# First stage with the norms taken behind the products; feed forward in steps of four tiles

## The chip, the cores and the metric

The kernel runs on one core of a Trainium2 chip. Five engines work side by side, each in the order of its own queue: TensorE (PE, with its weight loads PEld), VectorE (DVE), ScalarE (ACT), GpSimd (POOL) and SyncE (SP), which here only issues transfers. They wait for each other on semaphores. The metric is the device time of one execution in microseconds (us), as the median of the runs; a profile of one more execution gives the trace.

## The reference, cut to what matters

Four layers are run one after the other over 4,096 rows of 256 numbers in float32, each as `x = x + attention(layernorm(x))` and `x = x + feed_forward(layernorm(x))`. Two of the parts are changed.

The first is layer 0's attention and the routing behind it. The keys and values are 64 rows of context for each of 4 batches:

```python
logits = einsum('bqd,bkd->bqk', layernorm(x), ctx) / sqrt(256)
logits = where(mask < -1.0, mask, logits)
x = x + softmax(logits) @ ctx
feat = layernorm(x)                               # the input of the experts' part
norm = layernorm(feat) * ln_g + ln_b              # scale and shift of layer 0's experts
scores = norm @ centroids.T                       # 8 experts; each takes 512 rows
```

The experts' part of layer 0 reads `norm` and its result is added to `feat`, and that to `x`.

The second is the end of layer 2's attention block, with the norm that opens its next part:

```python
y = layernorm(x + attention) * g2 + b2
ff = relu(y @ lin1 + lin1_b) @ lin2 + lin2_b      # 256 to 1,024 to 256
x = x + layernorm(y + ff) * g3 + b3
xn = layernorm(layernorm(x)) * gamma + beta       # and max|xn| over all rows
```

## The kernel before, in words

The rows lie in SBUF as 32 tiles of 128 rows by 256 columns. The program is a row of stages with a barrier between them: `context_attention` (the first stage, tiles named `ca_`), `assigned_experts` (`ae_`), attention, experts and attention of layers 1 and 2, `feed_forward` (`ff_`), `quantised_product` (`qp_`) and layer 3 (`ge_`).

In a stage each engine has a list of steps, each with a lag, written by hand. `run_lagged` walks the tiles in pairs, and with lag 4 a step handles tile t-4 in the turn in which a step of lag 0 handles tile t. Within a turn the steps run in the order of the list, and an engine that waits in one step holds up all the steps behind it. `flat` (already there, L423) does the same tile by tile.

A norm is made by the class `Norm`: two instructions on VectorE find mean and variance (L112, L114), two on GpSimd add the epsilon and raise to the power -0.5 (L119, L122), and one on VectorE applies it (L127). The class `Flip` transposes a tile with two TensorE transposes (L141) and ScalarE copies it from PSUM (L146).

**First stage.** Per tile three norms: of x before the logits (L127 into `ca_h`), of the sum (into `rows`), and of that norm again (`ca_n`), which GpSimd scales and shifts (L273, L275), which is stored for the experts (L363, and a transfer to DRAM per four tiles, L251), transposed and multiplied with the centroids (L414). ScalarE copies both transposed tiles and the attention weights. SyncE issues all loads first, then waits for them and raises `tiles_loaded` for VectorE.

**Feed forward.** Per tile TensorE makes 8 pieces of the hidden layer (16 matmuls of 128 columns, L1788), of which ScalarE passes four (L1770) and VectorE four (L1687) through the relu, and then 8 products of 256 columns that sum to the result (L1798). A matmul in float32 stands in the trace as two records. Around it four norms are taken per tile (before, of y+ff, of the new x, and of that again). The order on TensorE:

```python
over_tiles(pe, lambda u: run_lagged(u, [(2, hidden), (1, turn), (3, project)]), 3)
```

`assigned_experts` is not rebuilt, but it works in the shape that the feed forward is to have: 512 rows at once, hidden pieces of 512 columns (L1052), ScalarE alone for the activation, and four sums side by side in two PSUM banks (L1062).

## Time before, and how to read the profile

| | us |
|---|---|
| median of three runs | 2269.39 (2268.57 to 2273.99) |
| profiled execution, its own time | 2279.7 |
| span of its trace | 2278.0 |
| first stage, from 0 to the first issue of the next | 209.4 |
| feed forward, from its first norm to the next stage | 1326.25 to 1610.44 |
| busy over the span: TensorE / VectorE / GpSimd / ScalarE | 1971.2 / 1295.6 / 1028.6 / 708.9 |

The span runs from the first to the last instruction of the trace; 1.7 us of the execution lie around it. Busy time is the sum of the instructions of an engine, and a long share of it over the whole program says little about one stage, so each changed stage is read by itself. In a timeline a row gives the start, the length, the engine, the line of the kernel, the operation with the tiles that it writes and reads, and how many records are merged (`x4`). The note in brackets says how long the engine sat idle before it and what released it.

### The profile page before, as it was taken

How to read it: one execution, taken by the hardware profiler on the slowest of the kernel's cores; microseconds unless marked ns; L12 is line 12 of the kernel's file. 1: busy time of each engine (PE TensorE's matmuls, PEld its weight loads, DVE VectorE, ACT ScalarE, POOL GpSimd, SP SyncE). 2: the span in 40 equal slices, each digit the busy share in tenths (PEclk: the TensorE clock that was granted, in tenths of full speed). 3: DMA queues.
4: the chain of work that ended last, by engine and by line, in shares of the span. 5: the costliest groups of instructions: out<-in, count | busy, mean ns of one | idle time of the engine just before them, and what ended most of it. 6: DMA issues, size and time to landing. Idle time of an engine off the chain costs nothing. (4 is left out here: it accounts for less than half of the span.)

```text
span 2278.0 us, 35312 instructions
## 1 busy us (share of the span) xinstructions
PE 1971.2 (87%) x11838; PEld 1488.6 (65%) x11838; DVE 1295.6 (57%) x3474; ACT 708.9 (31%) x1624; POOL 1028.6 (45%) x1768
## 2 busy tenths in 40 slices
PE   5884499995999869999799989997479997999995
PEld 3552266664888859999678878887168884344442
DVE  5885777503777440000289848998767762454452
ACT  1331122221555612222144521111135542333341
POOL 4885133432333534444178738999212210124335
PEclk9999999997999579999899999999569996999998
DMA  7002032321000258888400000000000000112111
GB/s 269 29 20 106 10 116 68 114 70 33 22 25 8 75 223 324 327 327 332 153 26 27 9 1 1 1 1 1 1 1 2 2 1 9 38 29 49 37 32 44
DMA packets 57984, 168.57 MB, mean 74 GB/s; under 512 B 10125, under 2 KB 36237, under 8 KB 45069
## 3 DMA queue, kind: packets, MB, share of 16 engines
q0 software_dynamic: 18048, 100.42, 12.0%
q1 hardware_dynamic: 39758, 65.90, 9.2%
q8 instruction: 98, 1.61, 0.3%
q14 instruction: 80, 0.66, 0.1%
HBM read 144.27 MB, written 22.02 MB: 73 GB/s over the span
## 5 line engine op out<-in xcount | busy, mean ns | idle before, releaser
L1506 DVE COPY e_res<-banks 128x256 f32<-128x256 f32 x39 | 16.6, 425 | 270.9 <-PE banks L1468 270.9
L567 PEld LDWEIGHTS banks<-h_vbd,h_pT 128*128 128x128 f32 x1280 | 152.8, 191 | 21.8 <-ACT h_pT L710 20.1
L567 PE MATMUL banks<-h_vbd,h_pT 128*128 128x34 f32 (+1 forms) x1280 | 158.1, 277 | 1.5 <-ACT h_pT L710 1.5
L119 POOL TENSOR_TENSOR h_ln_rstd<-h_ln_mv,eps 128x1 f32<-128x1 f32 x64 | 12.1, 190 | 316.3 <-DVE h_ln_mv L114 316.3
L1460 PEld LDWEIGHTS banks<-e_rowsT,e_w 128*128 128x128 f32 x1248 | 147.3, 194 | 6.4 <-DMA e_w<-in_w2b 4.5
L1460 PE MATMUL banks<-e_rowsT,e_w 128*128 128x128 f32 x1248 | 147.6, 277 | 4.1 <-DMA e_w<-in_w2b 4.1
L1468 PE MATMUL banks<-e_w,e_hid 128*128 128x256 f32 x624 | 147.4, 379 | 0.0
L1062 PE MATMUL banks<-ae_w,ae_hid 128*128 128x256 f32 x512 | 123.9, 385 | 0.0
L1788 PEld LDWEIGHTS banks<-ff_hT,sec 128*128 128x128 f32 x1024 | 120.7, 194 | 4.2 <-issue 1.8
L1788 PE MATMUL banks<-ff_hT,sec 128*128 128x128 f32 x1024 | 121.2, 277 | 2.1 <-ACT ff_hid L1770 1.6
L1052 PE MATMUL banks<-ae_rowsT,ae_w 128*128 128x512 f32 x256 | 122.0, 605 | 0.8 <-ACT ae_rowsT L970 0.8
L1468 PEld LDWEIGHTS banks<-e_w,e_hid 128*128 128x128 f32 x624 | 112.6, 190 | 12.1
L146 ACT ACTIVATE h_hT<-banks 128x256 f32<-128x256 f32 x96 | 36.9, 384 | 254.6 <-PE banks L141 254.6
L1798 PE MATMUL banks<-sec,ff_hid 128*128 128x256 f32 x512 | 115.6, 379 | 0.0
L1062 PEld LDWEIGHTS banks<-ae_w,ae_hid 128*128 128x128 f32 x512 | 93.4, 190 | 22.5 <-issue 12.3
L656 DVE TENSOR_REDUCE h_mx<-banks 128x16 f32<-128x1024 f32 (+1 forms) x96 | 100.2, 1044 | 8.7 <-PE banks L545 8.6
L1798 PEld LDWEIGHTS banks<-sec,ff_hid 128*128 128x128 f32 x512 | 94.9, 190 | 11.6
L660 DVE TENSOR_TENSOR h_p<-banks,h_mx 128x1024 f32<-128x1024 f32 (+1 forms) x96 | 100.5, 1047 | 3.3
L710 ACT ACTIVATE h_pT<-banks 128x512 f32<-128x512 f32 x160 | 95.6, 597 | 15.2 <-PE banks L556 15.2
L556 PE MATMUL banks<-sec,h_p 128*128 128x128 f32 x640 | 98.8, 278 | 1.4 <-ACT h_pT L710 1.1
L1495 ACT ACTIVATE e_hid<-banks 128x512 f32<-128x512 f32 x78 | 46.6, 597 | 171.6 <-PE banks L1460 171.6
L975 ACT ACTIVATE ae_hid<-banks,sec 128x512 f32<-128x512 f32 x64 | 44.0, 687 | 165.4 <-PE banks L1052 165.4
(424 smaller groups left out, 4795.5 us busy)
## 6 DMA issues: line engine op xcount, KB each, us to landing
e_w<-in_w1b POOLq DMA_DIRECT2D x39, 1024.0 KB, 5.6
e_w<-in_w2b POOLq DMA_DIRECT2D x39, 1024.0 KB, 7.7
ae_w<-in_w1a SPq DMA_DIRECT2D x8, 1024.0 KB, 5.2
ae_w<-in_w2a SPq DMA_DIRECT2D x8, 1024.0 KB, 7.5
h_got<-expert_results SPq DMA_DIRECT2D x64, 128.0 KB, 2.0
ge_spread<-gates SPq DMA_DIRECT2D x16, 512.0 KB, 6.5
x<-in_x SPq DMA_DIRECT2D x8, 512.0 KB, 6.3
normed_rows<-rows SPq DMA_DIRECT2D x8, 512.0 KB
```

Source lines behind the costliest of these rows:

```text
L556: last = nc.tensor.transpose(p_bank[:, j * P:(j + 1) * P], p[:, at:at + P], ident)
L567: last = nc.tensor.matmul(mix_bank[:, j * W:(j + 1) * W], pT[:, at:at + P], v4[:, t // TPB, j, :], start=True, stop=True)
L656: nc.vector.tensor_reduce(mx[:, :].rearrange("p (g h) -> p g h", g=G), by_head, AX, ALU.max).then_inc(shifted, 1)
L660: nc.vector.tensor_tensor(p[:, q * WIDE:(q + 1) * WIDE].rearrange("p (g h j) -> p g h j", g=G, j=KEYS), by_head, mx[:, :].rearrange("p (g ...
L710: nc.scalar.activation(pT[:, at:at + 512], p_bank[:, :], ACT.Copy).then_inc(p_copied, 1)
L1052: last = nc.tensor.matmul(ps[3 + f % 3][:, :], w1s[:, at:at + P], rowsT[:, c * SHARE:(c + 1) * SHARE], start=(c == 0), stop=(c == DC - 1))
L1062: last = nc.tensor.matmul(ps[6 + a // 2][:, a % 2 * D:(a % 2 + 1) * D], hid[:, f * SHARE + a * P:f * SHARE + (a + 1) * P], w2s[:, (g * FC ...
L1460: last = nc.tensor.matmul(ps[1 + (t * BLOCKS + j) % 3][:, f % PER * P:(f % PER + 1) * P], w1s[:, at:at + P], rowsT[:, q * D + c * P:q * D ...
L1468: last = nc.tensor.matmul(ps[4 + q][:, 0:D], hid[:, f * P:(f + 1) * P], w2s[:, at:at + D], start=(f == 0), stop=(f == FC - 1))
L1495: nc.scalar.activation(hid[:, j * HALF:(j + 1) * HALF], ps[1 + (t * BLOCKS + j) % 3][:, :], ACT.Gelu).then_inc(hid_set, 1)
L1788: last = nc.tensor.matmul(ps[1 + half][:, j * P:(j + 1) * P], lin1[:, c, f * P:(f + 1) * P], hT[:, q * D + c * P:q * D + (c + 1) * P], sta ...
L1798: last = nc.tensor.matmul(ps[3 + q][:, 0:D], hid[:, q * F + f * P:q * F + (f + 1) * P], lin2[:, f, :], start=(f == 0), stop=(f == FC - 1))
```

## The change

**First stage.** The logits are taken from x itself: x is transposed as loaded, and multiplied with keys whose mean over the 256 columns has been taken off and which are scaled by 1/16 (`columns`, made once by `centre`). The factor of the norm is multiplied into the 64 logits of a row. Eight more columns beside the keys give each row's products with the weighted, centred centroids; eight more beside the values (`mixture`) give the same for what attention adds; VectorE adds the two, and multiplies all scores by the second norm's factor at the stage's end. Norm of the sum and norm of that norm are found from one mean and variance (`find_sum_factors`); ScalarE writes both results (`keep`): `rows` without scale and shift, and x. The experts' scale and shift are applied by ScalarE where `assigned_experts` copies the gathered rows. SyncE loads 512 single numbers for them (`affine0`) ahead of x, and raises no counter of tiles. The order of the steps stands in the diff.

**Feed forward.** Eight steps of four tiles. Hidden pieces have 512 columns, ScalarE passes all of them, and also applies the norm before (`normalise`) and the scale and shift of the transposed copy (`copy`). VectorE multiplies and adds the later norms with four `scalar_tensor_tensor` a tile. `z` and `hT` lie in a part of `sec2` that is free by then. In layer 2's attention one more load brings `affine2`.

```diff
                 sp.dma_start(k.sec0[:, :], k.d_sec0).then_inc(k.loaded0, 16)
+                with nc.allow_non_contiguous_dma(reason="512 numbers, one a partition"):
+                    sp.dma_start(k.affine0[:, :], k.d_rows[0:2 * D].rearrange("(j p) -> p j", p=P)).then_inc(affine_loaded, 16)
...
+                    load(c)
...
+                def find_sum_factors(t, q, _):
+                    mean, var = sum_mv[:, 2 * t:2 * t + 1], sum_mv[:, 2 * t + 1:2 * t + 2]
+                    pool.wait_ge(sum_stats, t * 2 + 2)
+                    nc.gpsimd.tensor_scalar(both3[:, 0, t:t + 1], var, LN_EPS, None, ALU.add).then_inc(sum_factors, 1)
+                    nc.gpsimd.tensor_scalar(both3[:, 1, t:t + 1], var, 1.0 + LN_EPS, LN_EPS ** 2, ALU.mult, ALU.add).then_inc(sum_factors, 1)
+                    pool.wait_ge(sum_factors, t * 3 + 2)
+                    nc.gpsimd.tensor_tensor(both3[:, :, t:t + 1], both3[:, :, t:t + 1], k.neghalf.unsqueeze(1).to_broadcast([P, 2, 1]),
+                                            ALU.pow).then_inc(sum_factors, 1)
+                    pool.wait_ge(sum_factors, t * 3 + 3)
+                    nc.gpsimd.tensor_scalar(less3[:, :, t:t + 1], both3[:, :, t:t + 1], mean, -1.0, ALU.mult, ALU.mult).then_inc(sum_set, 1)
+                    nc.gpsimd.tensor_scalar(grow[:, t:t + 1], both3[:, 0, t:t + 1], 1.0, None, ALU.add).then_inc(sum_set, 1)
+                flat([(5, find_sum_factors), (0, find_factor)])
...
+                    if t % EACH == 0:
+                        c = t // EACH
+                        dve.wait_ge(chunk_loaded[c], 32)
...
+                    nc.vector.bn_stats(st[:, 6 * q:6 * q + 6], x[:, cols(t)]).then_inc(stats_done, 1)
+                    dve.wait_ge(stats_done, t * 2 + 1)
+                    nc.vector.bn_aggr(mv[:, 2 * t:2 * t + 2], st[:, 6 * q:6 * q + 6]).then_inc(stats_done, 1)
                 def soften(t, q, _):
...
                     dve.wait_ge(scored, t + 1)
+                    dve.wait_ge(factor_set, t + 1)
+                    nc.vector.tensor_scalar(s, ps[2 + q][:, 0:KEYS], rstd[:, t:t + 1], None, ALU.mult).then_inc(soft, 1)
+                    at_least(dve, score_set, t - 3)
+                    nc.vector.tensor_copy(rated[:, r * EXPERTS:(r + 1) * EXPERTS], ps[2 + q][:, KEYS:BESIDE]).then_inc(soft, 1)
+                    dve.wait_ge(soft, t * SOFT + 1)
+                    dve.wait_ge(mask_tested, t // EACH + 1)
+                    nc.vector.copy_predicated(s, use_mask[:, at:at + KEYS], mask[:, cols(t, KEYS)]).then_inc(soft, 1)
                     dve.wait_ge(soft, t * SOFT + 3)
                     nc.vector.tensor_reduce(negmax[:, q:q + 1], s, AX, ALU.max, negate=True).then_inc(soft, 1)
...
                 def add(t, q, _):
+                    r = t % 4
+                    nc.vector.tensor_tensor(x[:, cols(t)], ps[6 + q][:, 0:D], x[:, cols(t)], ALU.add).then_inc(added, 1)
+                    dve.wait_ge(soft, t * SOFT + 2)
+                    nc.vector.tensor_tensor(by_expert[:, :, t:t + 1], ps[6 + q][:, D:MIXED].unsqueeze(2),
+                                            rated[:, r * EXPERTS:(r + 1) * EXPERTS].unsqueeze(2), ALU.add).then_inc(score_set, 1)
+                    dve.wait_ge(added, t + 1)
+                    nc.vector.bn_stats(sum_st[:, 6 * q:6 * q + 6], x[:, cols(t)]).then_inc(sum_stats, 1)
+                    dve.wait_ge(sum_stats, t * 2 + 1)
+                    nc.vector.bn_aggr(sum_mv[:, 2 * t:2 * t + 2], sum_st[:, 6 * q:6 * q + 6]).then_inc(sum_stats, 1)
...
+                flat([(3, weigh), (2, soften), (0, stats), (4, add)])
...
+                nc.vector.tensor_tensor(by_expert, by_expert, both3[:, 1:2, :].to_broadcast([P, EXPERTS, TILES]), ALU.mult).then_inc(score_set, 1)
...
+                def copy(t, q, _):
+                    act.wait_ge(turned, t + 1)
                     at_least(act, scored, t - 1)
+                    nc.scalar.activation(xT[:, q * D:(q + 1) * D], ps[q][:, 0:D], ACT.Copy).then_inc(copied, 1)
...
                 def keep(t, q, _):
+                    act.wait_ge(sum_set, t * 2 + 2)
+                    nc.scalar.activation(rows[:, cols(t)], x[:, cols(t)], ACT.Identity, scale=both3[:, 1, t:t + 1],
+                                         bias=less3[:, 1, t:t + 1]).then_inc(kept, 1)
+                    act.wait_ge(kept, t + 1)
+                    nc.scalar.activation(x[:, cols(t)], x[:, cols(t)], ACT.Identity, scale=grow[:, t:t + 1],
+                                         bias=less3[:, 0, t:t + 1]).then_inc(grown, 1)
+                flat([(1, copy), (3, copy_attention), (2, exponential), (5, keep)])
...
                 def score(t, q, _):
+                    pe.wait_ge(copied, t + 1)
+                    at_least(pe, soft, (t - 2) * SOFT + 2)
                     for c in range(DC):
+                        last = nc.tensor.matmul(ps[2 + q][:, 0:BESIDE], xT[:, q * D + c * P:q * D + (c + 1) * P], columns4[:, c, t // TPB, :],
                                                 start=(c == 0), stop=(c == DC - 1))
                     last.then_inc(scored, 1)
...
+                    nc.tensor.matmul(ps[6 + q][:, 0:MIXED], attnT[:, q * P:(q + 1) * P], mixture3[:, t // TPB, :],
                                      start=True, stop=True).then_inc(mixed, 1)
+                flat([(1, score), (3, turn_attention), (0, turn), (3, mix)])
...
-                    nc.scalar.activation(rowsT[:, c * SHARE:(c + 1) * SHARE], turn_bank[:, :], ACT.Copy).then_inc(copied, 1)
+                    nc.scalar.activation(rowsT[:, c * SHARE:(c + 1) * SHARE], turn_bank[:, :], ACT.Identity,
+                                         scale=k.affine0[:, c:c + 1], bias=k.affine0[:, DC + c:DC + c + 1]).then_inc(copied, 1)
...
+        def result_bank(s, a):
+            return ps[4 + a][:, 0:D] if s == STEPS - 1 else ps[4 + 2 * (s % 2) + a // 2][:, a % 2 * D:(a % 2 + 1) * D]
...
+                def add_norm(t, q, _):
...
+                    nc.vector.scalar_tensor_tensor(part, y[:, cols(t)], mean(post_mv, t), row("g3"), ALU.subtract,
+                                                   ALU.mult).then_inc(gained, 1)
+                    dve.wait_ge(gained, t + 1)
+                    dve.wait_ge(post_set, t + 1)
+                    dve.wait_ge(shifted, t + 1)
+                    nc.vector.scalar_tensor_tensor(x[:, cols(t)], part, one(post_rstd, t), x[:, cols(t)], ALU.mult,
+                                                   ALU.add).then_inc(x_set, 1)
...
+                flat([(AHEAD + 5, add_norm), (AHEAD + 4, add), (0, stats), (AHEAD + 6, norm_of_norm)])
...
+                flat([(AHEAD + 4, find_post_factor), (0, find_factor), (AHEAD + 5, find_sum_factor), (1, scale), (AHEAD, shift)])
...
+                def normalise(t):
+                    act.wait_ge(factor_set, t + 1)
+                    at_least(act, turned, t - RING + 1)
+                    at_least(act, scaled, (t - RING + 1) * 2)
+                    nc.scalar.activation(of_ring(z, t), y[:, cols(t)], ACT.Identity, scale=one(rstd, t),
+                                         bias=one(offset, t)).then_inc(z_set, 1)
...
+                for at in range(1 - AHEAD, TILES):
+                    s, i = at // N, at % N
+                    if at >= 0:
+                        hidden(s, 2 * i)
+                    if 0 <= at + AHEAD - 1 < TILES:
+                        normalise(at + AHEAD - 1)
+                    if at >= 0:
+                        hidden(s, 2 * i + 1)
+                    if 0 <= at + AHEAD - 2 < TILES:
+                        copy(at + AHEAD - 2)
...
+                def hidden(s, f):
+                    if f == 0:
+                        pe.wait_ge(copied, (s + 1) * N * DC)
+                    at_least(pe, hid_set, s * FC + f - 2 if f > 2 else s * FC)
+                    for c in range(DC):
...
+                def sums(s, f):
+                    pe.wait_ge(hid_set, s * FC + f + 1)
+                    if f == 0:
...
+                    for a in range(N):
+                        last = nc.tensor.matmul(result_bank(s, a), hid[:, f * WIDE + a * P:f * WIDE + (a + 1) * P], lin2[:, f, :],
+                                                start=(f == 0 and a % 2 == 0), stop=(f == FC - 1), skip_group_check=True)
...
+                for t in range(N):
+                    turn(t)
+                for s in range(STEPS - 1):
+                    hidden(s, 0)
+                    hidden(s, 1)
                     for f in range(FC):
+                        sums(s, f)
+                        if f + 2 < FC:
+                            hidden(s, f + 2)
+                        if f % 2 == 0:
+                            turn((s + 1) * N + f // 2)
+                s = STEPS - 1
+                for f in range(FC):
+                    hidden(s, f)
```

## Rows read from the trace of the kernel before

**Rows 1.** Busy time by stretch: PE, PEld, DVE, ACT, POOL, clock, DMA share, GB/s

```profile
150.00:185.00 35.00, 28.95 (x93) 18.69 (x92) 29.07 (x97) 11.59 (x44) 27.95 (x59) 1.00 0.09 31
...
1345.10:1570.00 224.90, 211.84 (x1435) 195.85 (x1433) 194.82 (x540) 39.71 (x140) 198.15 (x370) 1.00 0.00 1
...
1584.80:1610.50 25.70, 0.00 (x0) 0.00 (x0) 17.08 (x46) 0.00 (x0) 22.53 (x43) 0.60 0.00 1
```

**Rows 2.** Timeline of the first stage: start, length, engine, line

```profile
34.95 1.22 PE L403 MATMUL banks<-sec,ca_attnT 64*128 64x256 f32 x2
...
36.10 0.69 PE L141 MATMUL banks<-sec,ca_h 128*128 128x128 f32 x2
36.37 0.23 PEld L389 LDWEIGHTS banks<-sec,ca_attn 128*128 128x128 f32 x1
...
36.88 0.38 ACT L146 ACTIVATE ca_hT<-banks 128x256 f32<-128x256 f32 x1 [2.54 <-PE banks L141]
37.16 0.26 ACT L352 ACTIVATE ca_attnT<-banks 64x128 f32<-64x128 f32 x1
...
37.32 1.11 PE L395 MATMUL banks<-sec,ca_hT 128*128 128x64 f32 x4 [0.32 <-ACT ca_hT L146]
...
37.56 0.19 ACT L357 ACTIVATION_READ_ACCUMULATOR ca_prob<-ca_logit,ca_negmax 128x1 f32 x1
...
38.36 1.22 PE L403 MATMUL banks<-sec,ca_attnT 64*128 64x256 f32 x2
...
147.55 1.11 PE L395 MATMUL banks<-sec,ca_hT 128*128 128x64 f32 x4 [0.32 <-ACT ca_hT L146]
...
153.04 1.11 PE L395 MATMUL banks<-sec,ca_hT 128*128 128x64 f32 x4 [0.32 <-ACT ca_hT L146]
```

**Rows 3.** Timeline at the first stage's start and end

```profile
6.63 0.23 DVE L289 CAST ident<-sec 128x128 bf16<-128x128 f32 x1 [5.38 <-DMA sec<-in_sec]
...
18.72 0.43 DVE L112 BATCH_NORM_STATS2 ca_ln_st<-x 128x6 f32<-128x256 f32 x1 [11.86 <-SPq L242]
...
205.08 0.41 ACT L363 ACTIVATE rows<-ca_n 128x256 f32<-128x256 f32 x1
...
209.41 0.35 SPq L791 DMA_DIRECT2D ae_w<-in_w1a  x1
```

**Rows 4.** Single lines: times in ns, min/median/max

```profile
L1349 ACT ACTIVATE r_rows<-x,r_offset,r_rstd x32: 589/599/601, 755.9 to 793.4; 128x256 f32<-128x256 f32 x32
...
L2409 POOL TENSOR_TENSOR ge_post_rstd<-ge_post_rstd,neghalf x8: 1017/1017/1017, 2009.3 to 2263.3; 128x4 f32<-128x4 f32 x8
...
L1166 DVE SCALAR_TENSOR_TENSOR x<-h_got,gate,x x32: 471/950/954, 1130.4 to 1288.2; 128x256 f32<-128x256 f32 x32
```

**Rows 5.** Two matmul lines: times in ns, min/median/max

```profile
L403 PE MATMUL banks<-sec,ca_attnT x64: 631/710/792, 31.5 to 189.7; 64*128 64x256 f32 x64
...
L1798 PE MATMUL banks<-sec,ff_hid x512: 379/379/382, 1342.1 to 1584.4; 128*128 128x256 f32 x171
```

**Rows 6.** Timeline of PE where the experts run in steps of four tiles

```profile
355.89 1.97 PE L1062 MATMUL banks<-ae_w,ae_hid 128*128 128x256 f32 x8
357.70 1.88 PE L1052 MATMUL banks<-ae_rowsT,ae_w 128*128 128x512 f32 x4
...
359.44 0.64 PE L1041 MATMUL banks<-sec,ae_rows 128*128 128x128 f32 x4
359.92 1.89 PE L1062 MATMUL banks<-ae_w,ae_hid 128*128 128x256 f32 x8
```

**Rows 7.** Timeline: first norm and first products of the feed forward, next stage

```profile
1326.25 0.43 DVE L112 BATCH_NORM_STATS2 ff_pre_st<-y 128x6 f32<-128x256 f32 x1 [0.90 <-PEq L162]
...
1331.06 5.31 PE L1788 MATMUL banks<-ff_hT,sec 128*128 128x128 f32 x32 [0.47 <-ACT ff_hT L146]
...
1610.44 0.19 DVE L1872 TENSOR_REDUCE qp_topT<-peak 128x1 f32<-128x32 f32 x1 [0.83 <-PEq L162]
```

**Rows 8.** Group of VectorE in the feed forward: busy, mean ns

```profile
L127 DVE TENSOR_SCALAR y<-x,ff_outer_mv,ff_outer_rstd 128x256 f32<-128x256 f32 x32 | 25.4, 793 | 4.1 <-POOL ff_outer_rstd L122 4.1
```

More of the change, by code:

```diff
@@ new lines, in _ @@
+                for c in range(DC):
+                    last = nc.tensor.matmul(ps[2][:, 0:B * KEYS], k.ones[:, :], ctxT[:, c, :, 0:KEYS], start=(c == 0), stop=(c == DC - 1))
+                last.then_inc(summed, 1)
+                pe.wait_ge(affine_loaded, 16)
+                for c in range(DC):
+                    nc.tensor.matmul(ps[4][:, EXPERTS:2 * EXPERTS], shift[:, c:c + 1].to_broadcast([P, P]), centroids[:, c, :],
+                                     start=(c == 0), stop=(c == DC - 1))
@@ new lines, in _ @@
+                pe.wait_ge(centred, DC)
+                for c in range(DC):
+                    last = nc.tensor.matmul(ps[4][:, 0:EXPERTS], k.ones[:, :], weighted3[:, c, :], start=(c == 0), stop=(c == DC - 1))
+                last.then_inc(summed, 1)
+                pe.wait_ge(centred, 2 * DC)
+                for b in range(B):
+                    for c in range(DC):
+                        last = nc.tensor.matmul(ps[5][0:KEYS, b * EXPERTS:(b + 1) * EXPERTS], ctxT[:, c, b, 0:KEYS], central3[:, c, :],
+                                                start=(c == 0), stop=(c == DC - 1))
@@ L391, in score, with turn @@
+                last.then_inc(summed, 1)
+                def turn(t, q, _):
+                    if t % EACH == 0:
+                        pe.wait_ge(chunk_loaded[t // EACH], 32)
+                    at_least(pe, copied, t - 1)
+                    for c in range(DC):
+                        last = nc.tensor.transpose(ps[q][:, c * P:(c + 1) * P], x[:, t * D + c * P:t * D + (c + 1) * P], k.ident)
+                    last.then_inc(turned, 1)
                 def score(t, q, _):
-                    pe.wait_ge(flip.copied, t + 1)
@@ L1673, in _ @@
             def _(dve):
+                nc.vector.tensor_tensor(after[:, :], row("b2"), row("lin2_b"), ALU.add).then_inc(after_set, 1)
                 def stats(t, q, _):
[L1675 to L1689 removed]
@@ L1773, in _, with copy @@
-                over_tiles(act, lambda u: run_lagged(u, [(1, copy), (2, hidden)]), 2)
+                def normalise(t):
[4 more added lines that the diff above has]
+                                         bias=one(offset, t)).then_inc(z_set, 1)
+                def copy(t):
+                    s, a = t // N, t % N
+                    act.wait_ge(turned, t + 1)
+                    at_least(act, hid_made, (s - 1) * FC)
+                    for c in range(DC):
+                        at = (s % 2 * DC + c) * WIDE + a * P
+                        nc.scalar.activation(hT[:, at:at + P], ps[0][:, c * P:(c + 1) * P], ACT.Identity, scale=gain2[:, c:c + 1],
+                                             bias=shift2[:, c:c + 1]).then_inc(copied, 1)
@@ L1793, in project, with turn @@
[L1793 to L1798 removed]
+                def turn(t):
+                    pe.wait_ge(z_set, t + 1)
+                    at_least(pe, copied, t * DC)
+                    for c in range(DC):
+                        last = nc.tensor.transpose(ps[0][:, c * P:(c + 1) * P], of_ring(z, t)[:, c * P:(c + 1) * P], k.ident)
+                    last.then_inc(turned, 1)
@@ L1799, in project @@
+                pe.wait_ge(hid_set, STEPS * FC)
+                pe.wait_ge(added, s * N)
+                for a in range(N):
+                    for f in range(FC):
+                        last = nc.tensor.matmul(result_bank(s, a), hid[:, f * WIDE + a * P:f * WIDE + (a + 1) * P], lin2[:, f, :],
                                                 start=(f == 0), stop=(f == FC - 1))
-                    last.then_inc(projected, 1)
-                over_tiles(pe, lambda u: run_lagged(u, [(2, hidden), (1, turn), (3, project)]), 3)
+                    last.then_inc(res_made, 1)
```

475 lines of the change are left out of this document (221 added, 254 removed).

## The prediction, made before the change was run

> **What bounds the kernel now.** I read the page's groups first, to see which stages the two changed ones are, then the windows by stretch, because busy shares over the whole span say nothing about one stage, and last the timeline where a stage starts and ends.
>
> The first stage lasts 209.4 us [rows 3]. It has two parts. For 18.7 us VectorE has no tile: its statistics begin when SyncE, which must issue all its loads before it counts the first as arrived, lets it go, after an idle stretch of 11.86 us [rows 3]. After that a tile costs 3.41 us early, while only the attention steps run, and then, all steps joined, 5.49 us (L403 stands at 34.95 and 38.36, later L395 at 147.55 and 153.04) [rows 2]. In the window from 150 to 185 TensorE is busy for 28.95 of 35 us and VectorE for 29.07, GpSimd for 27.95, ScalarE for 11.59 [rows 1]. No one engine is full: the reader is to see a loop. TensorE's queue is in order, and a score waits for ScalarE's copy of the transposed tile, which waits for the transposes.
>
> TensorE is also slow here. A product of 256 columns has a median of 710 ns in this stage and 379 ns in the feed forward [rows 5]. The clock column shows 1.00 in both [rows 1], so I go by durations: nearly a factor of two is that between the two levels, 1.2 and 2.4 GHz, and this stage runs at the lower.
>
> The feed forward lasts 284.2 us [rows 7]. In its steady window TensorE is busy for 211.84 of 224.90 us with 1435 records, and VectorE for 194.82 and GpSimd for 198.15 [rows 1]. A tile has 50 records of TensorE (two for each of 24 products, two transposes), so the window holds 28 tiles and a part of one, 8.03 us each by 28: 7.57 of TensorE, 6.96 of VectorE, 7.08 of GpSimd. The last product starts at 1584.4 [rows 5], and in the 25.7 us after it only VectorE and GpSimd work [rows 1].
>
> **First stage, its start.** Statistics of tile 0 now wait for chunk 0 alone, but stand behind `centre`, and that behind `sec0`, which is there at 6.63 [rows 3], and `affine0`, which is issued behind it. The chain of `centre` is four rounds between TensorE and VectorE and twelve small VectorE instructions; at VectorE's mean here of 29.07/97 = .30 [rows 1] these are 3.7, and the rounds at .8 each 3.2. I take 7, so 13.8, bounds 12 to 19 (512 transfers of four bytes may land late). The first attention copy then comes some 5.7 later, at 19.5.
>
> **First stage, spacing.** Removed per tile: TensorE's second pair of transposes and the products with the centroids; three wide norms, one statistics pair and the mask test of each tile on VectorE; three wide passes and one power on GpSimd. What is left of each queue alone: TensorE a score (37.32 to 38.36: 1.04), a mix (34.95 to 36.10: 1.15), two transposes .69 and that of the attention .42, overlapping by .2 (36.10, 36.58) [rows 2], 3.2 in all. VectorE 29.07/35 × 5.49 = 4.56 before, less three norms at .47, the least of a wide pass with two operands [rows 4], less one .43 [rows 3], plus two small ones at .25: 3.2. GpSimd has 7 instructions at its mean of 27.95/59 = .47: 3.3; with both powers at 1.02, the price on 4 columns [rows 4], 4.4. ScalarE: .38 + .26 + .40 + two passes at .599, the price of a wide pass with scale and bias per row [rows 4]: 2.2.
>
> But ScalarE's order closes a loop: `keep` for tile t-5 stands ahead of the copy of the next turned tile, and with it everything that TensorE does next hangs on it. Around the loop: copy of the turned tile until the score starts .44 (36.88 to 37.32); the score 1.04; attention's transposition until the copy starts .70 (weights from 36.37, copy from 37.16, .79, of which ScalarE spends some .1 on the copy before); that copy and the exponential with its read-out .50 (37.16 to 37.66) [rows 2]; two passes of `keep` 1.15 (.599 each, less some overlap) [rows 4]. Sum 3.83 us per tile. It lies above every queue's own sum, so it sets the pace; the ends are 3.15 (only TensorE's queue counts) and 4.5 (GpSimd at its upper price).
>
> **First stage, sum.** 19.5 + 31 × 3.83 = 138.2. The first two turns have no `keep` (2 × 1.15) and the last two no score (1.9): −4.2. Behind the last copy of attention come mix 1.3, add and statistics 1.4, factors 2.0, the first `keep` .66, and store and barrier 3.9: I read that from the last `keep` starting at 205.08 and ending .41 later, to the next stage's issue at 209.41 [rows 3]. Together 9.3. The next stage starts at 143.3 instead of 209.4: **−66 us**. With the spacing at 3.15 it is −87, at 4.5 −45.
>
> Early in the stage, at a spacing of 3.41, the products have the same low durations as later (631 to 792 ns from 31.5 to 189.7) [rows 2, 5]. A tile then had 768 columns of products in its records (4 × 64, 2 × 256), 225 per us; afterwards it has 816 (4 × 72, 2 × 264) in 3.83, 213. No more work per time than where the level was low gives no reason for it to rise, so I keep the low durations. The Trainium skill, "TensorE: Matmul & The Clock Gate", section "Part 4: PE-mode transpose", says that transposes do not count as busy time for the clock in the way other products do. By it the change, which lowers the share of transposes, could lift the clock; the products alone then would need half their time and the sum would be that of case B. The rows cannot part the two.
>
> **Experts' part of layer 0.** ScalarE's two copies of 512 columns per expert get scale and bias. They lie behind eight result records, 1.81 us from start to next start [rows 6], against a copy that grows by a tenth: 0. Stores and gathers are as before. The Trainium skill, "ScalarE: Activation LUTs", section "Table sets: the hidden batching unit", says identity is in every table set, so that no reload falls in beside the Gelu. No row here shows identity beside Gelu; case E is the other way.
>
> **Feed forward, its start.** Before, from the first statistics (1326.25) to the first product (1331.06) were 4.81 us [rows 7], through the same stations. Now TensorE needs four tiles turned. Each further tile has five GpSimd instructions at 198.15/370 = .54 [rows 1], 2.6: 4.81 + 3 × 2.6 = 12.4, and ScalarE's normalisation of a fifth tile ahead of the fourth copy .3: 1339. The early products run at the lower level: 32 records took 5.31 [rows 7], and four records of four times the columns take 1.74 later [rows 6], 3.5 for a tile's, so +2 once.
>
> **Feed forward, steps.** The experts' stage has the same shape: 1.81 per eight result records, 1.74 per hidden piece, .48 to the next line for four transposes (359.44 to 359.92), .24 for two [rows 6]. A step: 8 × (1.74 + 1.81) + 4 × .24 = 29.4, or 7.34 per tile, if nothing holds TensorE up. The others must fit. VectorE: 6.96, less four relus at its mean of 194.82/540 = .36 [rows 1], less four norms at .793 [rows 8], plus four two-operand passes at .471 to .954 [rows 4]: 4.2 to 6.2. GpSimd loses three wide passes from 7.08. ScalarE gets eight pieces of 512 columns per four tiles (at most 1.2 each by the 256-column pass of .6: 2.4 per tile), one normalisation .6 and two half copies .7: 3.7. All stay below 7.34, and a relu has another piece's 1.74 + 1.81 to hide in. So seven steps are 205.8.
>
> **Feed forward, its end.** Last step: 8 hidden pieces 13.9, the last relu .9, 32 products 14.5. Behind the last product one and a fraction of a tile remain on VectorE: before, 46 instructions took 17.08 of 25.7 [rows 1]; I take 22 by .37 and two waits for GpSimd, 10. That is 39, and .8 to the barrier's end. 1339 + 2 + 205.8 + 39 + .8 = 1586.6 against 1610.44 [rows 7]: **−24 us**. Ends: −28 if the tail is 6; −5 if VectorE's two-operand passes all take .95 and GpSimd's waits are added, so that it runs at TensorE's pace and its backlog is left behind.
>
> **Loads.** 512 numbers for layer 2 are one transfer more ahead of the gathered arrivals: 0 to +1.
>
> **Sum.** −66 − 24 = −90 against the profiled execution's own 2279.7: 2189.7. That execution lies 10.3 above the median of three, 2269.39; I take the same distance for the new kernel: **2179**.
>
> **Rivals.**
> *B, the first stage runs at 3.15.* Either `keep` is done before the loop comes to it (its factors are a turn old), or the clock rises. For it: the early 3.41, when ScalarE had no `keep`. Against: the serial order of ScalarE's list. 31 × .68 = 21 less: 2158.
> *C, GpSimd sets 4.5.* Its power is then 1.02 also on two columns [rows 4]. 31 × .67 = 21 more: 2200.
> *D, the feed forward gains nothing steady.* VectorE's two-operand passes take .95 instead of .471, their median and least [rows 4], and its waits for GpSimd in order bring a turn back to 8. +21: 2200.
> *E, the table is reloaded* at each change between Gelu and identity, of which there are 16 in the experts' part, at an estimated 1.3: +20, 2200.
> *F, the first stage's spacing stays* at 5.49, the change does not do what it says: only the start is won. 31 × 1.65 = 51 more: 2230, with the earlier end taken by the store 2246.
> *G, slower than before.* All steps of a tile follow each other, since four lists are now walked tile by tile with shorter lags: transposition .7, copy .44, score 1.04, softening 1.2, exponential .5, weighing .5, transposition and copy .96, mix 1.15, add and statistics 1.4, factors 2.0, both `keep` 1.15, about 11 us. The stage decides the sign from a spacing of 3.83 + 90/31 = 6.7 on, when it would be 2269. At 9 it is 2340. Against: the lags put five tiles in flight, and a score waits for nothing of its own tile but the copy.
>
> **How the numbers follow.** Forecast .55 (own range 2165 to 2195), B .15, C .14, D .08, E .03, F .03, G .02. The range 2150 to 2208 takes in B, C, D, E and the bounds of the start of each stage; F and G and some mishaps stay outside. Within 0.3% (6.8 us), about what a measurement of this kernel can tell from no change, is 2263 to 2276; no case lies there, so .01 for combinations; slower .02, faster .97.
>
> **What would show it.** In the profile after: the first statistics at 12 to 19; the score line's starts 3.8 apart in the middle of the stage, and the idle time of TensorE there put down to ScalarE's copy; score and mix records still at the low durations; the next stage's first issue near 143. In the feed forward no idle time of TensorE inside a step, 29.4 from step to step, the last product about 11 us before the next stage. A score whose start follows VectorE or GpSimd, or products of 256 columns at 379 ns in the first stage, would make it wrong.

## The result, and the profile after

The changed kernel takes 2162.78 us (median of 4 runs, 2159.1 to 2166.05), against 2270.77 for the kernel before (4 runs): ratio 0.9523, 95% interval 0.9501 to 0.9544, 108 us less. Forecast were 2179 and a range of 2150 to 2208.

Stage by stage, from first instruction to first instruction in the two traces:

| | before | after | change | forecast |
|---|---|---|---|---|
| first stage | 209.41 | 130.55 | −78.9 | −66 |
| experts' part of layer 0 | 326.8 | 327.5 | +.7 | 0 |
| feed forward | 284.19 | 252.26 | −31.9 | −24 |
| all the rest | 1457.6 | 1449.1 | −8.5 | 0 |
| span | 2278.0 | 2159.4 | −118.6 | −90 |

The rest is unchanged code, but for one more small load in layer 2. Its 8.5 us are mostly the distance between two single executions: the one of before lay 10.3 us above its median, as the prediction noted, and in the trace of run 12 below, which leaves these stages as before, they take 1450.8. Half of the 8.5 lies in layer 3's last part (`ge_`), which takes 399.1 us in the trace of before, 394.8 in that of the changed kernel and 389.8 in that of run 6. The busy time of its first 50 us in the three, in this order (columns as in [rows 1]), shows a granted clock of .61, .66 and .73:

```profile
1878.94:1928.94 50.00, 38.49 (x108) 22.02 (x108) 8.92 (x33) 8.57 (x12) 2.44 (x4) 0.61 0.05 11
1764.58:1814.58 50.00, 38.48 (x117) 21.71 (x117) 11.14 (x48) 9.74 (x14) 2.44 (x4) 0.66 0.05 11
1768.50:1818.50 50.00, 38.46 (x128) 21.92 (x129) 13.56 (x53) 10.55 (x16) 2.44 (x4) 0.73 0.04 11
```

So a total can move by 5 us without any change in the code; the stage times are what to compare. The two changed stages gave 110.8 us.

Timeline of the changed kernel at the first stage's start and end (for [rows 3]): ScalarE's first and last copy of an attention, the first statistics, the last `keep`, the next stage.

```profile
12.96 0.41 DVE L328 BATCH_NORM_STATS2 ca_st<-x 128x6 f32<-128x256 f32 x1
...
19.21 0.27 ACT L396 ACTIVATE ca_attnT<-banks 64x128 f32<-64x128 f32 x1 [1.43 <-PE banks L452]
...
121.38 0.27 ACT L396 ACTIVATE ca_attnT<-banks 64x128 f32<-64x128 f32 x1 [0.23 <-PE banks L452]
...
126.67 0.60 ACT L403 ACTIVATE x<-x,ca_less,ca_grow 128x256 f32<-128x256 f32 x1
130.55 0.35 SPq L833 DMA_DIRECT2D ae_w<-in_w1a  x1
```

Statistics start at 12.96 instead of 18.72, the first copy of an attention comes at 19.21 (forecast 19.5), and 9.17 us lie behind the last (forecast 9.3). The whole surprise is between the two: 102.2 us where 114.5 were expected.

Timeline of ScalarE and TensorE over one turn there (for [rows 2]):

```profile
83.21 0.27 ACT L396 ACTIVATE ca_attnT<-banks 64x128 f32<-64x128 f32 x1 [1.43 <-PE banks L452]
83.38 0.34 ACT L390 ACTIVATE ca_prob<-ca_logit,ca_negmax 128x64 f32<-128x64 f32 x1
...
83.71 0.59 ACT L400 ACTIVATE rows<-x,ca_less,ca_both 128x256 f32<-128x256 f32 x1
...
84.33 0.60 ACT L403 ACTIVATE x<-x,ca_less,ca_grow 128x256 f32<-128x256 f32 x1
...
84.84 0.36 ACT L384 ACTIVATE ca_xT<-banks 128x256 f32<-128x256 f32 x1
...
85.25 1.13 PE L443 MATMUL banks<-ca_columns,ca_xT 128*128 128x72 f32 x4 [0.48 <-ACT ca_xT L384]
...
86.18 0.42 PE L452 MATMUL banks<-sec,ca_prob 128*64 128x128 f32 x1
...
86.64 0.27 ACT L396 ACTIVATE ca_attnT<-banks 64x128 f32<-64x128 f32 x1 [1.43 <-PE banks L452]
```

Read it as a ring: each start follows the one above, and the last line is the first one again, 3.43 us later. Only two idle times stand in it, 1.43 of ScalarE for TensorE and .48 of TensorE for ScalarE: the two wait for each other in turn. Neither is full.

Busy time by stretch of the changed kernel (columns as in [rows 1]): the middle of the first stage, the steps of the feed forward, its end.

```profile
60.00:110.00 50.00, 42.79 (x132) 26.90 (x132) 38.75 (x183) 28.63 (x87) 34.02 (x103) 1.00 0.12 43
1290.00:1440.00 150.00, 150.00 (x549) 99.63 (x549) 95.85 (x254) 55.12 (x107) 106.53 (x214) 1.00 0.00 1
1489.00:1497.40 8.40, 0.00 (x0) 0.00 (x0) 7.14 (x19) 0.00 (x0) 4.14 (x7) 0.67 0.00 1
```

In the feed forward's steps TensorE is busy for 150.00 of 150 us, VectorE for 64%. The timeline of its start, of the same place in two steps, and of its end (for [rows 7]):

```profile
1245.16 0.42 DVE L1737 TENSOR_TENSOR ff_after<-rows 128x256 f32<-128x256 f32 x1 [0.90 <-PEq L162]
...
1252.64 0.66 PE L1869 MATMUL banks<-sec 128*128 128x128 f32 x2 [1.96 <-ACT sec L1840]
...
1255.26 0.66 PE L1869 MATMUL banks<-sec 128*128 128x128 f32 x2 [1.97 <-ACT sec L1840]
...
1257.79 2.93 PE L1878 MATMUL banks<-sec 128*128 128x512 f32 x3 [1.87 <-ACT sec L1840]
...
1267.41 0.38 PE L1869 MATMUL banks<-sec 128*128 128x128 f32 x2
...
1276.47 1.88 PE L1878 MATMUL banks<-sec 128*128 128x512 f32 x4
...
1278.18 1.89 PE L1887 MATMUL banks<-sec,ff_hid 128*128 128x256 f32 x8
...
1279.91 1.88 PE L1878 MATMUL banks<-sec 128*128 128x512 f32 x4
...
1295.84 0.38 PE L1869 MATMUL banks<-sec 128*128 128x128 f32 x2
...
1474.22 14.08 PE L1912 MATMUL banks<-sec,ff_hid 128*128 128x256 f32 x64 [0.78 <-ACT ff_hid L1849]
1497.42 0.19 DVE L1985 TENSOR_REDUCE qp_topT<-peak 128x1 f32<-128x32 f32 x1 [0.83 <-PEq L162]
```

The first product comes 12.63 us after the stage's start; a hidden piece takes 1.71 and eight results 1.73 from start to start; the step of four tiles, from transposes at 1267.41 to those at 1295.84, is 28.43. The last product ends at 1488.30, and 9.1 us follow (25.7 before).

### The profile page after: what moved, and what is told of

The parts are those of the page before. It is cut to its first block and busy times, and to the rows that moved or that the text cites. A ratio compares the mean times of both kernels' runs of the same rounds, so it can differ in the third digit from the quotient of the medians.

```text
span 2159.4 us, 32501 instructions
## 1 busy us (share of the span) xinstructions
PE 1906.0 (88%) x10906; PEld 1380.7 (64%) x10906; DVE 1146.4 (53%) x3112; ACT 755.0 (35%) x1593; POOL 877.7 (41%) x1544
## 3 DMA queue, kind: packets, MB, share of 16 engines
q0 software_dynamic: 18048, 100.42, 12.7%
q8 instruction: 90, 1.47, 0.3%
## 5 line engine op out<-in xcount | busy, mean ns | idle before, releaser
L1878 PE MATMUL banks<-sec 128*128 128x512 f32 x256 | 120.7, 604 | 1.9 <-ACT sec L1840 1.9
L1887 PE MATMUL banks<-sec,ff_hid 128*128 128x256 f32 x448 | 105.9, 379 | 0.0
L1887 PEld LDWEIGHTS banks<-sec,ff_hid 128*128 128x128 f32 x448 | 82.9, 190 | 22.1 <-issue 13.4
L758 ACT ACTIVATE h_p<-h_p 128x1024 f32<-128x1024 f32 (+1 forms) x96 | 88.2, 919 | 2.5 <-DVE h_p L702 2.5
```

What stands on the lines that cost most here:

```text
L758: nc.scalar.activation(p[:, at], p[:, at], ACT.Exp, scale=hd ** -0.5).then_inc(exped, 1)
L1878: last = nc.tensor.matmul(ps[1 + f % 3][:, :], lin1[:, c, f * P:(f + 1) * P], hT[:, at:at + WIDE], start=(c == 0), stop=(c == DC - 1))
L1887: last = nc.tensor.matmul(result_bank(s, a), hid[:, f * WIDE + a * P:f * WIDE + (a + 1) * P], lin2[:, f, :], start=(f == 0 and a % 2 == 0) ...
```

## Experiments

The theory: in the first stage the ring shown above sets the pace, in the feed forward TensorE's queue does. The main rival for each is another queue. The edits of 2 and 12 are made to the kernel before, that of 9 to the kernel of 3, all others to the changed kernel. Totals are medians of four runs (ten in 12) except where one run is named; the stage times are from the profiled one. Ratios are to the kernel before, measured beside each group of runs (2272.4 to 2273.3 us); the total of the changed kernel is from an earlier group, so a difference of some 5 us from it proves nothing by itself. Where the first stage is not edited, its end differs by .3 us between the traces (130.33 to 130.62).

**1 and 2. Each part alone.** The new first stage with the old feed forward, and the reverse (functions swapped whole, with the loads that each needs).

> The new first stage with the feed forward of before. If the two parts add up independently, the first stage ends at 130.5 us as in the full change and the feed forward lasts 284 us as before: about 79 us under the kernel before, some 2192 us. Rival: part of the 79 us is given back or gained in the stages behind (the experts' part would be longer than 327.5 us because its rows now get scale and shift from ScalarE, or its gathers come too early): then the sum of the stage times shows it, and the total is off from 2192 by more than 5 us.

> The kernel before with the new feed forward alone. Independent parts: the feed forward lasts 252 us instead of 284, the total falls by 32 us to about 2239 us. Rival: the new feed forward profits from the state that the new first stage leaves (nothing in between should carry that over): then it is longer than 252 here.

Measured: 2198.83 us (ratio 0.9668, 0.9642 to 0.9693) with the first stage at 130.35, the experts' part at 326.8 and the feed forward at 285.3; and 2236.96 us (0.9836, 0.9813 to 0.9858) with the feed forward at 252.3. The parts take off 74.5 and 36.3 us, 110.8 together, against 108 for both at once, the same within the intervals: the two parts are independent. The first total is 6.8 us above the 2192 expected, more than the 5 that the expectation named as the rival's sign. The stage times do not bear the rival out: the first stage gave its 79 us, and the experts' part is no longer than before. What is longer than in the trace of the changed kernel is unchanged code, layer 1's attention (217.4 us against 215.2) and layer 2's (208.6 against 207.5); and the old feed forward is 1.1 longer than in the trace of before. The same two attention stages take 218.5 and 208.6 in run 10, whose edit doesn't touch them either. That nothing at all is given back is not shown to better than these few us.

**3. `keep` moved into ScalarE's idle time.**

```diff
-                flat([(1, copy), (3, copy_attention), (2, exponential), (5, keep)])
+                flat([(1, copy), (6, keep), (3, copy_attention), (2, exponential)])
```

> The changed kernel, where ScalarE in the first stage writes the two results of a tile directly behind the copy of the next turned tile (one tile later than now) instead of between the exponential and that copy. Theory: the spacing of 3.43 us is a loop through ScalarE's order, of which the two passes are 1.13; behind the copy they lie in the 1.43 us in which ScalarE waits for TensorE. The loop is then about 2.3 and TensorE's own queue sets the pace, .93 + .21 + .57 + 1.15 = 2.9: spacing 2.9 to 3.1, the first stage ends near 117 us, the kernel some 13 us under the changed one. Rival: VectorE (78% busy) or the handing on of a tile through five lags sets 3.43: no change, stage end 130.5, or later by the one tile that the passes are put off.

Measured: 2147.69 us (ratio 0.9442, 0.9421 to 0.9464), 15 below the changed kernel; the first stage ends at 115.47, also 15 earlier. Its timeline, mixes of two tiles in a row, and its busy time in the stage's middle:

```profile
82.60 1.24 PE L457 MATMUL banks<-ca_mixture,ca_attnT 64*128 64x264 f32 x2
...
85.47 1.24 PE L457 MATMUL banks<-ca_mixture,ca_attnT 64*128 64x264 f32 x2
```
```profile
60.00:100.00 40.00, 40.00 (x127) 25.84 (x126) 36.41 (x171) 27.22 (x84) 32.63 (x98) 1.00 0.12 43
```

The spacing is 2.87, TensorE has no idle time left, and VectorE, put forward as the rival, works 36.41 of 40 us without being in anybody's way. The edit also puts `keep` one tile later, but it was not its factors that `keep` waited for: it starts at 83.71 in the changed kernel with no idle time before it. So the order of four steps on an engine that is 57% busy was worth 15 us.

**4. A third pass in the ring.**

```diff
+                    nc.scalar.activation(again[:, q * D:(q + 1) * D], x[:, cols(t)], ACT.Identity, scale=both3[:, 1, t:t + 1],
+                                         bias=less3[:, 1, t:t + 1])
                     act.wait_ge(kept, t + 1)
```

> The changed kernel with a third pass of ScalarE over 128x256 per tile in the first stage, into a tile that nobody reads, between the two that are there. Theory: the pass lies in the loop, although ScalarE is busy for only 57% of the stage: spacing 3.43 + .61 = 4.04, first stage 19 us longer (149.5), total some 2182. Rival (ScalarE has slack, another engine sets the pace): spacing stays 3.43, total 2163.

Measured: 2170.85 us (0.9551, 0.9528 to 0.9573), 8 above the changed kernel, and the first stage ends at 139.80, 9 later where 19 were expected. The pace did follow ScalarE, by .34 a tile (81.33 to 85.10 is 3.77) and not .61. Timeline of ScalarE:

```profile
81.33 0.27 ACT L397 ACTIVATE ca_attnT<-banks 64x128 f32<-64x128 f32 x1 [1.43 <-PE banks L455]
...
81.84 0.59 ACT L401 ACTIVATE rows<-x,ca_less,ca_both 128x256 f32<-128x256 f32 x1
82.33 0.59 ACT L403 ACTIVATE ca_again<-x,ca_less,ca_both 128x256 f32<-128x256 f32 x1
...
82.82 0.59 ACT L406 ACTIVATE x<-x,ca_less,ca_grow 128x256 f32<-128x256 f32 x1
83.31 0.36 ACT L385 ACTIVATE ca_xT<-banks 128x256 f32<-128x256 f32 x1
85.10 0.27 ACT L397 ACTIVATE ca_attnT<-banks 64x128 f32<-64x128 f32 x1 [1.43 <-PE banks L455]
```

Three passes in a row take 3 × .49 = 1.47 from start to start, the two of the changed kernel .62 + .51 = 1.13. There the second waits for the first's semaphore; with the third between them that wait is over when it is reached. 1.47 − 1.13 = .34.

**5. VectorE given more to do in the first stage**, one more statistics instruction per tile.

```diff
+                    nc.vector.bn_stats(more_st[:, 6 * q:6 * q + 6], x[:, cols(t)])
```

> The changed kernel with one more statistics instruction of VectorE per tile in the first stage (.42 us, on x, into a tile that nobody reads). Theory: VectorE is not in the loop (2.66 of 3.43 us busy), so the spacing stays 3.43, the stage 130.5, the total 2163; at most 1 us more at the stage's start. Rival (the lags hand VectorE's time on to TensorE): up to .42 x 31 = 13 us more.

Measured: 2161.83 us (0.9516, 0.95 to 0.9531), first stage 130.33. Its busy time in the stage's middle:

```profile
60.00:100.00 40.00, 34.24 (x107) 21.79 (x106) 34.66 (x157) 22.52 (x69) 28.12 (x82) 1.00 0.12 40
```

VectorE's busy time rose from 31.11 to 34.66 of 40 us and nothing moved. It is not in the ring.

**6. VectorE given more to do in the feed forward.**

```diff
                     nc.vector.bn_aggr(both(post_mv, t), post_st[:, 6 * q:6 * q + 6]).then_inc(post_stats, 1)
+                    for i in range(2):
+                        nc.vector.bn_stats(more_st[:, 12 * i + 6 * q:12 * i + 6 * q + 6], y[:, cols(t)])
```

> The changed kernel with two more statistics instructions of VectorE per tile in the feed forward (.84 us of work per tile, results unused). Theory: TensorE is full there, so the steps stay at 28.43 us; only the end grows, by about four tiles' worth, 2 to 4 us; total 2163 to 2168. Rival (VectorE holds the results' banks and so TensorE): up to .84 x 32 = 27 us more.

Measured: 2160.70 us (0.9505, 0.9481 to 0.953). Its busy time in the steps of the stage:

```profile
1290.00:1440.00 150.00, 150.00 (x549) 99.56 (x548) 107.26 (x296) 54.87 (x107) 108.70 (x211) 1.00 0.00 1
```

The transposes of one place stand at 1331.65 and 1360.08, 28.43 apart as before; the stage grew by 4.0 us, .6 of it where the last products wait for VectorE once, the rest behind them. The total did not grow with it because layer 3's last part was 5 us shorter in this execution, as shown above. Case D is out: VectorE doesn't hold TensorE in the steps, even with .72 us more per tile (the two instructions overlap a little; .84 was expected).

**7. GpSimd's wide passes put off at the feed forward's start.**

```diff
-                flat([(AHEAD + 4, find_post_factor), (0, find_factor), (AHEAD + 5, find_sum_factor), (1, scale), (AHEAD, shift)])
+                flat([(AHEAD + 4, find_post_factor), (0, find_factor), (AHEAD + 5, find_sum_factor), (3, scale), (AHEAD, shift)])
```

> The changed kernel, where GpSimd in the feed forward scales and shifts a tile three turns behind its factor instead of one. Now the first four tiles are turned 2.62 us apart, GpSimd's three small and two wide instructions, and the first product comes 12.63 us after the stage's start. Theory: with the wide passes put off, the four tiles come 1.9 to 2.0 apart (ScalarE's and TensorE's round trip) and the first product near 9.5 to 10.5, the steps of 28.43 us stay, since TensorE is full there: 2 to 3 us less in the stage, total some 2160. Rival: the passes come back later where GpSimd holds up the sums or the norms behind them: no gain or a loss.

Measured: 2156.72 us (0.95, 0.9474 to 0.9525). Timeline of TensorE at the stage's start, whose first instruction is at 1247.48:

```profile
1253.98 0.66 PE L1869 MATMUL banks<-sec 128*128 128x128 f32 x2 [0.99 <-ACT sec L1840]
1255.63 0.66 PE L1869 MATMUL banks<-sec 128*128 128x128 f32 x2 [0.99 <-ACT sec L1840]
1257.19 5.22 PE L1878 MATMUL banks<-sec 128*128 128x512 f32 x6 [0.90 <-ACT sec L1840]
```

The tiles are turned 1.65 us apart instead of 2.62, the first product starts 9.71 us after the stage's first instruction instead of 12.63, and the stage lasts 249.1 instead of 252.3. The gain is the 3.2 us of the stage; the total's 6 are not clear of its spread (2153.25 to 2164.49), and layer 3's last part was again 5 us shorter (390.0) in the profiled execution.

**8. Both orders together** (3 and 7).

> keep_first and scale_late together: the first stage ends at 115.5 us, the feed forward lasts about 249.5 us, total near 2145, 18 us under the changed kernel.

Measured: 2139.22 us (ratio 0.9427, 0.9404 to 0.945), the fastest kernel of this study: first stage 115.50, feed forward 249.1, as expected. That the total lies 6 below the 2145 expected is again layer 3's last part, 390.0 against 394.8 in the changed kernel's trace.

**9. Transposes by ordinary products.** The kernel of 3, with plain products in `turn` and `turn_attention`.

```diff
-                        last = nc.tensor.transpose(ps[q][:, c * P:(c + 1) * P], x[:, t * D + c * P:t * D + (c + 1) * P], k.ident)
+                        last = nc.tensor.matmul(ps[q][:, c * P:(c + 1) * P], x[:, t * D + c * P:t * D + (c + 1) * P], k.ident, start=True, stop=True)
```

> As keep_first, but the first stage's turning of x and of the attention is done by ordinary products with the identity in place of TensorE's transpose operation. In keep_first TensorE has no idle time in this stage (40.00 of 40 us) and still runs at the low level. Theory A (transposes do not count for the clock, and their share keeps it low): with no transpose operation left the stage's products fall to half their durations (L457 from 724 ns towards 380), and the spacing becomes that of another queue, near 2.6 (VectorE 36.41/40 x 2.87), the stage some 8 us shorter, though each turning is two records in place of one. Theory B (short products, 72 and 264 columns, keep the clock low whatever the transposes are): durations stay, each tile has three more records and the spacing grows by .3 to .7, the stage by 10 to 20 us.

Measured: 2182.60 us (0.9612, 0.9595 to 0.9628), first stage 151.15. Its timeline over one turn:

```profile
80.73 0.69 PE L452 MATMUL banks<-sec,ca_prob 128*64 128x128 f32 x2
81.35 0.93 PEld L434 LDWEIGHTS banks<-sec,x 128*128 128x128 f32 x4 [0.33 <-issue]
81.35 1.22 PE L434 MATMUL banks<-sec,x 128*128 128x128 f32 x4
...
84.74 0.69 PE L452 MATMUL banks<-sec,ca_prob 128*64 128x128 f32 x2
```

Every turning is two records where it was one, the spacing is 4.01, and L457 keeps its median of 724 ns: the level stayed low with TensorE never idle and no transpose operation in the stage. So the transposes are not what keeps it low here. Theory B's direction came; that short products are its cause is not shown. The loss, 1.14 per tile, was larger than either theory said: three more records, on average .38 each.

**10 and 11. More products in the first stage**, one of 384 columns per tile, and `range(3)` in the second.

```diff
                                      start=True, stop=True).then_inc(mixed, 1)
+                    for _ in range(1):
+                        nc.tensor.matmul(ps[4 + q][:, P:4 * P], k.ident, k.sec0[:, 0:3 * P], start=True, stop=True)
```

> The changed kernel with one more product of 384 columns per tile in the first stage (two records, into free columns of a bank, result unused). TensorE then has 816 + 768 columns per tile in place of 816. If the low level of the clock comes from too little work in TensorE's stream, it rises: L457 falls from 724 towards 380 ns and the spacing stays below 3.5 in spite of the added work. If it is something else in this stage, L457 stays at 724 and the spacing goes to about 4.6.

> The same with three such products per tile, 816 + 2304 columns. By the first theory the clock rises at the latest here, spacing about 4.1 with L457 at 380 ns; by the other L457 stays at 724 and the spacing goes to about 8.

Measured, one run each: 2153.68 us with the first stage at 123.10, and 2174.09 with 143.75. Scores of the first of the two:

```profile
38.89 0.97 PE L443 MATMUL banks<-ca_columns,ca_xT 128*128 128x72 f32 x4
43.04 0.97 PE L443 MATMUL banks<-ca_columns,ca_xT 128*128 128x72 f32 x4
46.34 0.63 PE L443 MATMUL banks<-ca_columns,ca_xT 128*128 128x72 f32 x4
49.17 0.67 PE L443 MATMUL banks<-ca_columns,ca_xT 128*128 128x72 f32 x4 [0.17 <-ACT ca_xT L384]
```

Up to 43 us a tile takes 4.15, with the low durations and one useless product more; TensorE has no idle time there and sets this pace itself. Then the four score records fall from .97 to .67 us and the spacing to 2.86. The engine has gone to its higher level (2.4 GHz): a record of the transposes falls from 421 to 272 ns. The granted clock is shown as 1.00 throughout. The stage ends 7.4 us earlier than in the changed kernel although it computes more; this is one execution, but the stage's end moves by .3 us from trace to trace. With three such products the level is high from 24 us on, but they take 2.2 us per tile themselves, TensorE is never idle and the spacing is 3.7. At the high level and with one such product the ring is the changed kernel's again; its two steps on TensorE, .93 and .46, are now .51 and .31: .41 + .51 + .31 + .50 + 1.13 = 2.86.

**12. The ring in the kernel before.** An edit to `keep` of that kernel.

```diff
                     act.wait_ge(affine, t * 2 + 2)
+                    nc.scalar.activation(again[:, q * D:(q + 1) * D], n[:, q * D:(q + 1) * D], ACT.Copy)
                     nc.scalar.activation(rows[:, cols(t)], n[:, q * D:(q + 1) * D], ACT.Copy).then_inc(kept, 1)
```

> The kernel before with one more ScalarE pass over 128x256 per tile in its first stage, ahead of the copy of the normed rows that is stored. Theory: the spacing of 5.49 us was a loop through ScalarE and TensorE as well, so a copy of .41 us makes it some 5.9 and the stage 10 to 13 us longer, though ScalarE is busy for a third of the stage. Rival: another queue (VectorE 83%, TensorE 83%, GpSimd 80%) or its handing on sets the pace, the stage stays at 209.4.

Measured: 2274.67 us (ratio 1.001, 0.9994 to 1.0026), first stage 209.27: nothing. Timeline of ScalarE in that kernel:

```profile
150.27 0.38 ACT L146 ACTIVATE ca_nT<-banks 128x256 f32<-128x256 f32 x1 [1.65 <-PE banks L141]
...
153.50 0.42 ACT L364 ACTIVATE ca_again<-ca_n 128x256 f32<-128x256 f32 x1 [0.29 <-POOL ca_n L276]
153.82 0.40 ACT L365 ACTIVATE rows<-ca_n 128x256 f32<-128x256 f32 x1
```

The added pass fell into the time in which ScalarE waits for the second transposed tile; at the same place in the trace of before that wait is 2.24, here 1.65:

```profile
150.53 0.38 ACT L146 ACTIVATE ca_nT<-banks 128x256 f32<-128x256 f32 x1 [2.24 <-PE banks L141]
```

So the expectation placed the pass wrongly. That the old spacing of 5.49 was a ring of copies and products too, with the stored copy outside it, fits the trace, but no run shows it: it stays argued.

## Why the prediction was right, and where it was off

**Direction, size, and which parts:** right. Both stages gave what their steps said and more, each alone as well (1, 2).

**First stage, start and end:** within .3 us (19.21 against 19.5, 9.17 against 9.3). At the start some of this is luck: the statistics came .8 earlier than forecast (12.96 against 13.8), and the way from them to the first copy of an attention took 6.25 and not 5.7. At the end the terms came one by one: 4.65 from the last copy to the last `rows` pass (forecast 4.7), .60 for the pass, and 3.9 behind it.

**First stage, spacing: the mechanism right, the size off.** The ring through ScalarE's order with `keep` in it is shown by 3 and 4, and that no other queue sets the pace by 3 and 5. Predicted .44 + 1.04 + .70 + .50 + 1.15 = 3.83; measured .41 + .93 + .46 + .50 + 1.13 = 3.43. The mis-sized terms are the second and third: I let the transposition of the attention begin with its weight load (PEld, 36.37 in [rows 2]) and the score last until the next engine record, so the load's .21 was counted, though it runs under the score. The second was taken up to the mix, 1.04 in [rows 2]; here the transposition of the attention follows the score, after .93. 31 × .40 = 12.4 us is nearly the whole miss of this stage.

**The clock in the first stage:** right that the change leaves it low. Rival B's time nearly came, for another reason; neither of its two mechanisms happened. The rule of the Trainium skill on transposes that the prediction weighed ("TensorE: Matmul & The Clock Gate", section "Part 4: PE-mode transpose") does not decide the level here: run 9 has no transpose operation and stays low, runs 10 and 11 have all of them and rise.

**Rivals:** C is out, GpSimd's power on two columns takes .73 us at the median (.71 to .76), not 1.02, and its queue is 68% busy. D is out (6): VectorE's four two-operand passes per tile take .51, .48, .69 and .57 us on average in the steps, not .95, and TensorE waits for none of them there. E is out: the copies of the experts' part take .78 us instead of .60 beside the Gelu, three tenths more where the prediction had one, and no table is loaded between them, as the Trainium skill, "ScalarE: Activation LUTs", section "Table sets: the hidden batching unit", has it. F and G did not happen. Timeline of ScalarE in the experts' part:

```profile
214.06 0.69 ACT L1018 ACTIVATE ae_hid<-banks,sec 128x512 f32<-128x512 f32 x1 [2.87 <-PE banks L1095]
214.64 0.77 ACT L1012 ACTIVATE ae_rowsT<-banks,affine 128x512 f32<-128x512 f32 x1
...
217.02 0.78 ACT L1012 ACTIVATE ae_rowsT<-banks,affine 128x512 f32<-128x512 f32 x1 [1.61 <-PE banks L1084]
```

**Feed forward:** the start was right (12.63 against 12.7), with GpSimd's five instructions per tile as its cause (2.62 us apart; 7). The prediction's sum has a slip there: 4.81 + 3 × 2.6 is 12.6 and not 12.4. Its tile of 8.03 us before the change is another: the window of [rows 1] holds 1435/50 = 28.7 tiles, of 7.84 us on average. No term of the sum rests on it. The step was 28.43 instead of 29.4: I read 1.81 and 1.74 off one place of another stage [rows 6], where the same pieces here take 1.73 and 1.71. That is 7 × .97 = 6.8 of the 8 us missed; the end was 37.9 instead of 39.8.

**The sum:** the two stages fell by 20.8 us more than forecast, yet the median is only 16.2 us below it. The rest is the step from the profiled execution to the median: I carried over its 10.3 us, but the new kernel's profiled execution is an ordinary one (span 2159.4 and 1.7 around it, 1.7 below the median). 2279.7 − 110.8 − 7.8 + 1.7 = 2162.8, where 7.8 is what the unchanged parts, the experts' among them, took less. So 4.6 of the 20.8 us that the stages were off did not show in the total.

## What to carry to other kernels

An engine that is half idle can set the pace: look for idle times of two engines that name each other, write the starts between them as a ring, and move whatever work can lie in one of the two waits out of the ring; that was 15 us for one line. Compare stage by stage: unchanged stages moved the total by 5 us here. When a ring's terms are read from a trace, take them from start to start of the same engine's kind of record, since weight loads run beneath the product before. A profiled execution's distance from its median belongs to that execution and is not carried to another kernel.

## What was not expected of the hardware

TensorE can be busy for all of a stretch by the profile, which models the ends of its products (40.00 of 40 us in 3, and in 9), and still stay at the low level, with the granted clock shown as 1.00; the durations tell it (a score record of 72 columns has 421 ns at the low level and 275 at the high one). One useless product of 384 columns per tile brought it to the high level at 43 us, and was worth 7.4 us in spite of its own time, in the one execution of it. What tells the streams that rise from those that don't is open; so is whether such a product would help the fastest kernel (8), which wasn't run.

Two ScalarE passes of .59 us follow each other in .49 without a wait on each other, in .62 with one.
